# The last block of a mixture-of-experts stage taken out of its loops, on one Trainium2 core

## Chip, cores and metric

One core of one Trainium2 chip. The metric is the device time of one execution in microseconds (us), the median of several runs; lower is better.

## What is computed

```python
x = x + attn(layernorm(x), ...)          # gated linear attention; x is (2, 1024, 256)
h = layernorm(x).reshape(2048, 256)
probs = softmax(h @ router_w.T)          # 8 experts
w = top_p_weights(probs, 0.9)            # largest probabilities up to 0.9 in sum, others 0
for e in range(8):                       # inner width 512
    g = silu(h @ gate_w[e].T)
    u = h @ up_w[e].T
    out += (g * u @ down_w[e].T) * w[:, e:e+1]
x = x + out
```

The kernel computes each expert only for the tokens that have a weight for it. Matmul operands are split into a high part (float32r) and a low part, and three products are added.

## The kernel before

The attention stage takes the first 150 us or so and is not touched. It leaves the normalised token rows, with the eight weights of each behind them, in a table in HBM, and x in the output.

**Routing and blocks.** Each expert's tokens are listed in `flat`, in blocks of 256 tokens (two tiles of 128). An expert has at least 3 blocks (`MINB`); places without a token point at rows past the table, which a scatter leaves out. `starts` holds in entries 0 to 8 the first block of each expert and the number of all blocks; each engine reads these to registers (`value_load`, a TENSOR_LOAD with checks behind it). In this run there are 25 blocks, 0 to 24; the last expert has blocks 22, 23 and 24.

**One block** passes these steps, each on its engine, with semaphores between them:
- GpSimd, `gather(b)` (L313): two indirect DMAs (L316) bring 128 rows each into `xg`. It runs 3 blocks ahead (`AHEAD`).
- VectorE, `take` (L971) copies the rows to `xcur`; `vec_weights` copies the weights.
- TensorE, `turn_x` (L1362): 4 transposes into the PSUM bank `pX`.
- ScalarE writes the high part `xhi` (L582), VectorE the low part `xlo` (`vec_x`, L981).
- TensorE, `gate_half` and `up_half` for each half h of the inner width (256 of 512): 12 matmuls each (`hidden`, L1344 to L1346), to `pG[h]` and `pU[h]`, one bank each, in two column ranges c of 256. One semaphore at the end of the twelve.
- ScalarE, `take_gate_half` (L551): silu into `gact[h]`. VectorE, `vec_hid` (L1001): the product into `hid[h]` (in the trace both tiles are called masked). ScalarE, `take_hid` (L558): high part `hhi[h]`. VectorE, `vec_hid_low` (L1006): low part `hlo[h]`. Each is one instruction of 512 columns.
- TensorE, `down_half` (L1379 to L1381): 12 matmuls that add half h into `pY`, one bank (`pVY`) that holds both output tiles u side by side; the outer loop is u.
- ScalarE, `sum_out` (L561): waits for `scatter_turn`, copies the block's tokens to `idx_s` (L564), waits for the down matmuls and writes both tiles, times their weights, to `ybuf` (L568). One semaphore (`y_tile_d`) after both.
- GpSimd, `scatter(b)` (L322): two indirect DMAs (L328) that add `ybuf` into the output in HBM.

**Order on TensorE** (`pe_block(j)`, L1385): gate 0, up 0, down half 1 of block j - 1, gate 1, up 1, `turn_x(j + 1)`, down half 0 of block j. So the second down half of the last block stands behind all loops (L1417), and `sum_out` of the last block as well (L605).

**Order on GpSimd**: for b from 1 to the number of blocks - 1, `gather(b + 3)` and then `scatter(b)`. A scatter first waits until scatter b - 1 has landed (L323), then gives ScalarE the turn to write `idx_s` (`scatter_turn`), waits for index and buffer and issues its two DMAs. The gathers for blocks 25 to 27 are issued too, and block 25 is transposed and split, with no use of the results.

**Order on VectorE** (`vec_block(j)`, L1010): half 0, weights, half 1's product, `vec_x(j + 1)`, half 1's low part, `take(j + 2)`, the index of gather j + 3. **On ScalarE** (`act_block(j)`, L572): gate half 0, high part 0, `sum_out(j)` for block j - 1, gate half 1, `xhi` of block j + 1, high part 1.

**Loops.** Each engine has the blocks of an expert as two unrolled blocks (b0, b0 + 1) and a loop from b0 + 2 to b1. Experts go in pairs; the first and the last pair are unrolled, the two between them are a loop. Weights of the next expert are split during an expert's first two blocks. SyncE waits at the end for all scatters (L251); then a drain and a barrier of all engines end the program (L58).

Of the kernel before, what the change touches and what calls it, by code (L numbers as in the profile page):

```python
# [5 lines left out]
def gla_moe_layer(nc, x, Wq, Wk, Wkg1, Wkg2, bkg2, Wv, Wg, bg, Wo, rw, gate_w, up_w, down_w, out):  # L6
# [14 lines left out]
    F32 = mybir.dt.float32  # L21
# [3 lines left out]
    P = 128  # L25
# [32 lines left out]
    with ExitStack() as ctx:  # L58
        def sb(name, shape, dt=F32):
            return ctx.enter_context(nc.sbuf_tensor(name, shape, dt))  # L60

        def sem(name):
# [44 lines left out]
        starts = sb("starts", [P, E + 1], I32)  # L107
# [9 lines left out]
        ybuf = sb("ybuf", [P, 2 * D])  # L117

# [43 lines left out]

            "turn_pool scatter_turn turn_vec turn_act all_done "
# [3 lines left out]

        pG = (pS[:, 0:2 * B], pQK); pU = (pS[:, 2 * B:4 * B], pGate); pXT = pX; pY = pVY
# [86 lines left out]
        def _(e):  # L255
# [80 lines left out]
            n_blocks = e.value_load(starts[0:1, E:E + 1], min_val=MINB * E, max_val=MAXB * E)  # L336
            with e.Fori(1, n_blocks) as b:
                gather(b + AHEAD)
                scatter(b)

        @block.scalar
        def _(e):
# [243 lines left out]

            def act_pair(pr, first, more):
                for q in range(2):
                    ei = 2 * pr + q
                    b0 = e.value_load(starts[0:1, bass.ds(ei, 1)], min_val=MINB, max_val=MAXB * E) if not (first and q == 0) else 0  # L590
                    b1 = e.value_load(starts[0:1, bass.ds(ei + 1, 1)], min_val=MINB, max_val=MAXB * E)
                    opening = first and q == 0
                    part = lambda m: (ei + 1, 1 - q, m)
                    split = more or q == 0
                    act_block(b0, opening, ((part(0),), (part(1),)) if split else ((), ()))
                    act_block(b0 + 1, False, ((part(2),), ()) if split else ((), ()))
                    with e.Fori(b0 + 2, b1) as j:
                        act_block(j, False)
# [5 lines left out]
            n_blocks = e.value_load(starts[0:1, E:E + 1], min_val=MINB * E, max_val=MAXB * E)  # L604
            sum_out(n_blocks)  # L605

        @block.vector
        def _(e):
# [355 lines left out]
            e.memset(starts[:, 0:1], 0).then_inc(S["starts_d"], 1)  # L964
            e.tensor_copy(starts[:, 1:E + 1], src[:]).then_inc(S["starts_d"], 1)
# [63 lines left out]

            def vec_pair(pr, first, more):  # L1030
                for q in range(2):
# [5 lines left out]
                    part = lambda m: (ei + 1, 1 - q, m)  # L1037
                    vec_block(ei, b0, first and q == 0, lists, list_at=None if last else b1,
# [21 lines left out]
        def _(e):  # L1060
# [289 lines left out]
            def gate_half(j, q, h, first):  # L1350
                if not first:
                    e.wait_ge(S[f"gact_d{h}"], j)
                hidden(pG[h], q, 0, h, f"g_ps{h}")
# [45 lines left out]

            def pe_pair(pr, first, more):  # L1400
                for q in range(2):
                    ei = 2 * pr + q
                    b0 = e.value_load(starts[0:1, bass.ds(ei, 1)], min_val=MINB, max_val=MAXB * E) if not (first and q == 0) else 0
                    b1 = e.value_load(starts[0:1, bass.ds(ei + 1, 1)], min_val=MINB, max_val=MAXB * E)
                    e.wait_ge(S["wlo_d"], 3 * ei + 3)
                    pe_block(b0, q, 1 - q, first and q == 0, ei + 1 if more or q == 0 else None)
                    pe_block(b0 + 1, q, q, False)
                    with e.Fori(b0 + 2, b1) as j:
                        pe_block(j, q, q, False)
# [6 lines left out]
            n_blocks = e.value_load(starts[0:1, E:E + 1], min_val=MINB * E, max_val=MAXB * E)  # L1416
            down_half(n_blocks - 1, 1, 1, "y_tile_ps")  # L1417
# [33 lines left out]
```

## Time and profile before

| | us |
|---|---|
| runs | 414.85, 415.22, 417.3 |
| median | 415.22 |
| profiled execution, its own time | 415.95 |
| its span in the profile | 414.2 |
| TensorE busy in the span | 382.6 (92%) |

Times in the rows further down are microseconds from the start of the span. PE is a TensorE matmul, PEld a TensorE weight load (it overlaps PE), DVE is VectorE, ACT is ScalarE, POOL is GpSimd, SP is SyncE; a name with q (POOLq) is that engine's sequencer. L568 is line 568 of the kernel. A matmul's end is modelled. A DMA_INDIRECT row shows the instruction on GpSimd, not its data on the way. In a timeline row the brackets hold how long the engine had been idle before and what ended that.

### The profile page before, as it was taken

To read this page: it belongs to the slowest core of one execution; us is meant where nothing else is said; L and a number is where in the kernel's file an instruction comes from. 1 tells how busy PE (TensorE), PEld (TensorE's weight loads), DVE (VectorE), ACT (ScalarE), POOL (GpSimd) and SP (SyncE) were. 2 spreads that over 40 slices of the span, in tenths; PEclk is the share of its full clock that TensorE was granted. 3 is DMA by queue.
4 is the path that set the end of the run, shared out by engine and by line. 5 is a ranking of instruction groups with operands and counts; after the bars stand their busy time and mean duration, and the time that the engine had idled before them with its cause. 6 is when DMAs were issued, how large, how long until landed. Compare 5 with 4: busy or idle time off the path is not lost.

```text
span 414.2 us, 9189 instructions
## 1 busy us (share of the span) xinstructions
PE 382.6 (92%) x3271; PEld 347.8 (84%) x3272; DVE 273.6 (66%) x606; ACT 206.6 (50%) x436; POOL 152.7 (37%) x137
## 2 busy tenths in 40 slices
PE   6999999999996875999999999999999999999970
PEld 6777777778774764999999999999999999999960
DVE  4799889779678684674684776754684774663430
ACT  3765776775673410444644545443554635534330
POOL 4000000000012003265555575555565564755553
PEclk9999999999999998899999999999999999999995
DMA  5801011011060301038246265283137254333332
GB/s 168 304 2 53 2 51 51 0 51 51 0 203 2 107 2 54 26 55 219 48 87 179 46 171 98 46 216 58 24 64 214 48 136 120 59 56 58 56 62 29
DMA packets 29198, 33.94 MB, mean 82 GB/s; under 512 B 5926, under 2 KB 23280, under 8 KB 29168
## 3 DMA queue, kind: packets, MB, share of 16 engines
q0 software_dynamic: 9888, 13.39, 18.9%
q1 hardware_dynamic: 17296, 19.08, 13.7%
q10 hardware_dynamic: 1984, 1.08, 0.9%
q8 instruction: 17, 0.28, 0.3%
q14 instruction: 13, 0.11, 0.1%
HBM read 23.33 MB, written 10.95 MB: 83 GB/s over the span
## 4 chain that ended last, share of the span: by engine, by line
PE 83%; DVE 6%; issue 3%; ACT 3%; DMA 2%; POOL 1%; POOLq 1%; DVEq 0%; ACTq 0%
PE pS L1344 7%; PE pS L1346 6%; PE pS L1345 6%; PE pVY L1379 5%; PE pQG L1344 5%; PE pQG L1345 5%; PE pQG L1346 5%; PE pVY L1380 5%; PE pVY L1381 5%; PE pS L1115 4%; PE pVY L1064 3%; PE pX L1366 3%; PE pQG L1069 2%; PE pO L1183 2%; PE pX L1218 2%
## 5 line engine op out<-in xcount | busy, mean ns | idle before, releaser
L328 POOL DMA_INDIRECT out_dram<-ybuf,idx_s x50 | 84.9, 1699 | 61.7 <-ACT ybuf L568 49.7
L316 POOL DMA_INDIRECT xg<-token_rows,idx_g x56 | 58.8, 1050 | 72.7 <-DVE idx_g L949 35.5
L1344 PE MATMUL pS<-xhi,whi 128*128 128x256 f32 x200 | 60.1, 301 | 2.4 <-DVE xlo L981 2.4
L1379 PE MATMUL pVY<-whi,hhi 128*128 128x256 f32 x200 | 59.1, 296 | 0.6 <-DVE hlo L1006 0.6
L1346 PE MATMUL pS<-xhi,wlo 128*128 128x256 f32 x200 | 57.5, 287 | 0.0
L1345 PE MATMUL pS<-xlo,whi 128*128 128x256 f32 x200 | 57.3, 286 | 0.0
L1344 PE MATMUL pQG<-xhi,whi 128*128 128x256 f32 x200 | 56.5, 283 | 0.0
L1380 PE MATMUL pVY<-wlo,hhi 128*128 128x256 f32 x200 | 56.4, 282 | 0.0
L1381 PE MATMUL pVY<-whi,hlo 128*128 128x256 f32 x200 | 56.3, 282 | 0.0
L1345 PE MATMUL pQG<-xlo,whi 128*128 128x256 f32 x200 | 56.3, 282 | 0.0
L1346 PE MATMUL pQG<-xhi,wlo 128*128 128x256 f32 x200 | 56.2, 281 | 0.0
L558 ACT ACTIVATE hhi<-masked 128x512 fp32r<-128x512 f32 x50 | 31.5, 630 | 44.8 <-DVE masked L1001 44.3
L1006 DVE TENSOR_TENSOR hlo<-masked,hhi 128x512 fp32r<-128x512 f32 x50 | 34.4, 688 | 19.1 <-ACT hhi L558 18.9
L1344 PEld LDWEIGHTS pS<-xhi,whi 128*128 128x128 f32 x200 | 38.7, 194 | 7.1 <-DVE xlo L981 5.4
L300 POOL TENSOR_TENSOR ties<-ties,earlier 128x640 f32<-128x640 f32 x1 | 1.5, 1536 | 116.8 <-DVE ties L661 116.8
L1345 PEld LDWEIGHTS pS<-xlo,whi 128*128 128x128 f32 x200 | 38.9, 194 | 0.0
L1346 PEld LDWEIGHTS pS<-xhi,wlo 128*128 128x128 f32 x200 | 38.8, 194 | 0.0
L1379 PEld LDWEIGHTS pVY<-whi,hhi 128*128 128x128 f32 x200 | 37.8, 189 | 0.8 <-DVE hlo L1006 0.8
L1380 PEld LDWEIGHTS pVY<-wlo,hhi 128*128 128x128 f32 x200 | 37.8, 189 | 0.0
L1344 PEld LDWEIGHTS pQG<-xhi,whi 128*128 128x128 f32 x200 | 37.8, 189 | 0.0
L1381 PEld LDWEIGHTS pVY<-whi,hlo 128*128 128x128 f32 x200 | 37.7, 189 | 0.0
L1345 PEld LDWEIGHTS pQG<-xlo,whi 128*128 128x128 f32 x200 | 37.7, 189 | 0.0
(227 smaller groups left out, 875.9 us busy)
## 6 DMA issues: line engine op xcount, KB each, us to landing
raw<-in_L_ffn_gate_w_dram SPq DMA_DIRECT2D x8, 512.0 KB, 3.9
raw<-in_L_ffn_up_w_dram SPq DMA_DIRECT2D x8, 512.0 KB, 5.2
raw<-in_L_ffn_down_w_dram SPq DMA_DIRECT2D x8, 512.0 KB, 6.2
out_dram<-x SPq DMA_DIRECT2D x7, 256.0 KB, 2.1
token_rows<-x2n SPq DMA_DIRECT2D x7, 256.0 KB, 2.2
xs<-in_L_attn_x_dram SPq DMA_DIRECT2D x2, 768.0 KB, 7.0
xg<-token_rows,idx_g POOLq DMA_INDIRECT x56, 2.8
out_dram<-ybuf,idx_s POOLq DMA_INDIRECT x50, 3.9
```

The costliest lines, as they stand in the source:

```text
L316: e.indirect_dma_start(out=xg[:, u, :], out_offset=None, in_=rows[:, :], in_offset=bass.IndirectOffsetOnAxis(ap=idx_g[:, u:u + 1], axis=0) ...
L328: e.indirect_dma_start(out=sums[:, :], out_offset=bass.IndirectOffsetOnAxis(ap=idx_s[:, u:u + 1], axis=0), in_=ybuf[:, u * D:(u + 1) * D], ...
L558: e.activation(hhi[h][:], hid[h][:], ACT.Copy).then_inc(S[f"hhi_d{h}"], 1)
L1006: e.tensor_tensor(hlo[h][:], hid[h][:], hhi[h][:].bitcast(F32), ALU.subtract).then_inc(S[f"hlo_d{h}"], 1)
L1064: last = e.matmul(dst, lhs(k), rhs(k), start=(k == 0), stop=(k == KD - 1))
L1115: last = e.matmul(to[:, u, r], k_inv[rows_of, b, :], q_pair[rows_of, :, b, :], start=True, stop=True, skip_group_check=True)
L1344: e.matmul(out_c, whi[q][:, w], xhi[:, x], start=(k == 0), stop=False)
L1345: e.matmul(out_c, whi[q][:, w], xlo[:, x], start=False, stop=False)
L1346: last = e.matmul(out_c, wlo[q][:, w], xhi[:, x], start=False, stop=(k == KD - 1))
L1379: e.matmul(y, hhi[h][:, x], whi[q][:, w], start=opens, stop=False, skip_group_check=True)
L1380: e.matmul(y, hhi[h][:, x], wlo[q][:, w], start=False, stop=False, skip_group_check=True)
L1381: last = e.matmul(y, hlo[h][:, x], whi[q][:, w], start=False, stop=ends, skip_group_check=True)
```

## The change

The last block is taken out of the loops on every engine.

- `starts` gets one more entry, the number of blocks minus 1 (the last block); VectorE writes it with one more instruction in the routing stage. Each engine but SyncE reads it.
- Last expert: ScalarE and VectorE loop over its blocks from b0 up to the last block, which is not among them; TensorE has b0 unrolled and loops from b0 + 1. Then comes the last block in functions of its own (`act_last`, `vec_last`, `pe_last`).
- The last block has no transposes, no `xhi` and `xlo`, no weight copy, no `take` and no gather index for blocks behind it. GpSimd's loop ends one earlier, so gather 27 is gone; gathers 25 and 26 stay.
- Half 1's up matmuls go in two parts of six, each into a bank of its own (`pGate`, `pO`) and with its own semaphore. Product, high part and low part of half 1 follow in two instructions of 256 columns each.
- The down matmuls of both halves are in one piece, with the loops turned: u is the innermost of h, c and u. Each output tile has its own bank (`pVY`, `pZ`), its own half of a new buffer `ybuf_last`, its own semaphore and its own scatter, which waits for that tile alone. The index comes from a new tile `idx_last`, written by ScalarE ahead. The last scatter does not wait for the landing of the one before.

```diff
@@ -107 @@
-starts = sb("starts", [P, E + 1], I32)
+starts = sb("starts", [P, E + 2], I32)
@@ -118 @@
+ybuf_last = sb("ybuf_last", [P, 2 * D]); idx_last = sb("idx_last", [P, 2], U32)
@@ -163 @@
+    "last_up_ps last_hid_d last_hhi_d last_hlo_d last_y_ps last_y_d "
@@ -168 @@
+pUpLast = (pGate[:, 0:B], pO[:, 0:B]); pYLast = (pVY[:, 0:D], pZ[:, 0:D])
@@ -335, GpSimd @@
     e.wait_ge(S["starts_d"], 2)
-    n_blocks = e.value_load(starts[0:1, E:E + 1], min_val=MINB * E, max_val=MAXB * E)
-    with e.Fori(1, n_blocks) as b:
+    last_block = e.value_load(starts[0:1, E + 1:E + 2], min_val=MINB * E - 1, max_val=MAXB * E - 1)
+    with e.Fori(1, last_block) as b:
         gather(b + AHEAD)
         scatter(b)
+    for u in range(2):
+        e.wait_ge(S["last_y_d"], u + 1)
+        e.indirect_dma_start(out=sums[:, :], out_offset=bass.IndirectOffsetOnAxis(ap=idx_last[:, u:u + 1], axis=0),
+                             in_=ybuf_last[:, u * D:(u + 1) * D], in_offset=None, compute_op=ALU.add,
+                             bounds_check=TOK - 1, oob_is_err=False).then_inc(S["scattered"], 16)
@@ -587, ScalarE @@
+    def act_last(j):
+        take_gate_half(j, 0)
+        take_hid(j, 0, False)
+        sum_out(j)
+        take_gate_half(j, 1)
+        e.activation(idx_last[:], flat[:, bass.ds(2 * j + 2, 2)], ACT.Copy)
+        e.wait_ge(S["y_tile_ps"], j)
+        for c in range(2):
+            e.wait_ge(S["last_hid_d"], c + 1)
+            cols = slice(c * B, (c + 1) * B)
+            e.activation(hhi[1][:, cols], hid[1][:, cols], ACT.Copy).then_inc(S["last_hhi_d"], 1)
+        e.wait_ge(S["wtile_d"], j + 1)
+        for u in range(2):
+            e.wait_ge(S["last_y_ps"], u + 1)
+            e.activation(ybuf_last[:, u * D:(u + 1) * D], pYLast[u], ACT.Copy, scale=wtile[:, u:u + 1]).then_inc(S["last_y_d"], 1)
@@ -594, act_pair @@
+            if not split:
+                last_block = e.value_load(starts[0:1, E + 1:E + 2], min_val=MINB * E - 1, max_val=MAXB * E - 1)
+                with e.Fori(b0, last_block) as j:
+                    act_block(j, False)
+                act_last(last_block)
+                return
@@ -604, ScalarE @@
-    n_blocks = e.value_load(starts[0:1, E:E + 1], min_val=MINB * E, max_val=MAXB * E)
-    sum_out(n_blocks)
@@ -964, VectorE @@
     e.memset(starts[:, 0:1], 0).then_inc(S["starts_d"], 1)
+    e.tensor_scalar(starts[:, E + 1:E + 2], src[:, E - 1:E], -1.0, None, ALU.add)
     e.tensor_copy(starts[:, 1:E + 1], src[:]).then_inc(S["starts_d"], 1)
     e.wait_ge(S["starts_d"], 2)
@@ -1030, VectorE @@
+    def vec_last(ei, j):
+        vec_hid(j, 0)
+        vec_hid_low(j, 0)
+        block_weights(ei, j, False)
+        e.wait_ge(S["gact_d1"], j + 1)
+        for c in range(2):
+            e.wait_ge(S["last_up_ps"], c + 1)
+            cols = slice(c * B, (c + 1) * B)
+            e.tensor_tensor(hid[1][:, cols], gact[1][:, cols], pUpLast[c], ALU.mult).then_inc(S["last_hid_d"], 1)
+        for c in range(2):
+            e.wait_ge(S["last_hhi_d"], c + 1)
+            cols = slice(c * B, (c + 1) * B)
+            e.tensor_tensor(hlo[1][:, cols], hid[1][:, cols], hhi[1][:, cols].bitcast(F32), ALU.subtract).then_inc(S["last_hlo_d"], 1)
@@ -1037, vec_pair @@
+            if last:
+                last_block = e.value_load(starts[0:1, E + 1:E + 2], min_val=MINB * E - 1, max_val=MAXB * E - 1)
+                with e.Fori(b0, last_block) as j:
+                    vec_block(ei, j, False, lists)
+                vec_last(ei, last_block)
+                return
@@ -1400, TensorE @@
+    def pe_last(j, q):
+        e.wait_ge(S["xlo_d"], j + 1)
+        gate_half(j, q, 0, False)
+        up_half(j, q, 0, False)
+        down_half(j - 1, q, 1, "y_tile_ps")
+        gate_half(j, q, 1, False)
+        e.wait_ge(S["hid_d1"], j)
+        for c in range(2):
+            for k in range(KD):
+                x = slice(k * B, (k + 1) * B)
+                at = WN + k * I + (2 + c) * P
+                e.matmul(pUpLast[c], whi[q][:, at:at + P], xhi[:, x], start=(k == 0), stop=False)
+                e.matmul(pUpLast[c], whi[q][:, at:at + P], xlo[:, x], start=False, stop=False)
+                last = e.matmul(pUpLast[c], wlo[q][:, at:at + P], xhi[:, x], start=False, stop=(k == KD - 1))
+            last.then_inc(S["last_up_ps"], 1)
+        e.wait_ge(S["y_tile_d"], j)
+        e.wait_ge(S["hlo_d0"], j + 1)
+        for h in range(2):
+            for c in range(2):
+                if h == 1:
+                    e.wait_ge(S["last_hlo_d"], c + 1)
+                at = 2 * WN + (2 * h + c) * D
+                for u in range(2):
+                    x = slice(c * B + u * P, c * B + (u + 1) * P)
+                    opens, ends = h == 0 and c == 0, h == 1 and c == 1
+                    e.matmul(pYLast[u], hhi[h][:, x], whi[q][:, at:at + D], start=opens, stop=False, skip_group_check=True)
+                    e.matmul(pYLast[u], hhi[h][:, x], wlo[q][:, at:at + D], start=False, stop=False, skip_group_check=True)
+                    last = e.matmul(pYLast[u], hlo[h][:, x], whi[q][:, at:at + D], start=False, stop=ends, skip_group_check=True)
+                    if ends:
+                        last.then_inc(S["last_y_ps"], 1)
@@ -1405, pe_pair @@
+            if not (more or q == 0):
+                last_block = e.value_load(starts[0:1, E + 1:E + 2], min_val=MINB * E - 1, max_val=MAXB * E - 1)
+                pe_block(b0, q, 1 - q, False)
+                with e.Fori(b0 + 1, last_block) as j:
+                    pe_block(j, q, q, False)
+                pe_last(last_block, q)
+                return
@@ -1416, TensorE @@
-    n_blocks = e.value_load(starts[0:1, E:E + 1], min_val=MINB * E, max_val=MAXB * E)
-    down_half(n_blocks - 1, 1, 1, "y_tile_ps")
```

## Rows read from the trace of the kernel before

**Rows 1.** Chain of waits, shares; a stretch: us, busy by engine, clock, DMA.

```profile
PE 83%; DVE 6%; issue 3%; ACT 3%; DMA 2%; POOL 1%; POOLq 1%; DVEq 0%; ACTq 0%
...
169.00:404.00 235.00, 230.91 (x1969) 225.70 (x1967) 146.26 (x282) 113.32 (x220) 133.89 (x98) 1.00 0.44 94
```

**Rows 2.** Line 58, the program's end: count, ns min/median/max, first and last start.

```profile
L58 POOLq DRAIN  x1: 9420/9420/9420, 404.5 to 404.5; - x1
L58 SPq DRAIN  x1: 7/7/7, 409.7 to 409.7; - x1
```

**Rows 3.** Timeline of GpSimd, 396 to 407 us: start, us, what, idle before.

```profile
396.25 1.62 POOL L328 DMA_INDIRECT out_dram<-ybuf,idx_s  x1 [2.25 <-ACT ybuf L568]
398.18 1.58 POOL L328 DMA_INDIRECT out_dram<-ybuf,idx_s  x1 [0.30 <-issue]
400.98 1.02 POOL L316 DMA_INDIRECT xg<-token_rows,idx_g  x1 [1.22 <-DVE idx_g L949]
...
404.07 1.62 POOL L328 DMA_INDIRECT out_dram<-ybuf,idx_s  x1 [0.81 <-issue]
406.00 1.58 POOL L328 DMA_INDIRECT out_dram<-ybuf,idx_s  x1 [0.31 <-issue]
```

**Rows 4.** Timeline of TensorE: start of block 22, end of block 24.

```profile
371.36 0.19 PEld L1344 LDWEIGHTS pS<-xhi,whi 128*128 128x128 f32 x1 [0.18 <-DVE xlo L981]
...
396.99 0.28 PE L1346 MATMUL pQG<-xhi,wlo 128*128 128x256 f32 x1
397.11 0.60 PE L1366 MATMUL pX<-ident,xcur 128*128 128x128 f32 x4
...
398.85 0.28 PE L1381 MATMUL pVY<-whi,hlo 128*128 128x256 f32 x1
399.72 0.39 PE L1379 MATMUL pVY<-whi,hhi 128*128 128x256 f32 x1 [0.59 <-DVE hlo L1006]
...
401.14 0.28 PE L1381 MATMUL pVY<-whi,hlo 128*128 128x256 f32 x1
```

**Rows 5.** Timeline of ScalarE, 394 to 403 us.

```profile
394.52 0.82 ACT L568 ACTIVATE ybuf<-pVY,wtile 128x256 f32<-128x256 f32 x2
395.88 0.60 ACT L551 ACTIVATE masked<-pQG 128x512 f32<-128x512 f32 x1 [0.54 <-PE pQG L1346]
397.74 0.60 ACT L582 ACTIVATE xhi<-pX 128x512 fp32r<-128x512 f32 x1 [1.26 <-PE pX L1366]
...
402.34 0.82 ACT L568 ACTIVATE ybuf<-pVY,wtile 128x256 f32<-128x256 f32 x2
```

**Rows 6.** Timeline of VectorE: routing stage, block 22, block 24.

```profile
159.73 0.43 DVE L976 COPY xcur<-xg 128x528 f32<-128x528 f32 x1 [2.83 <-DMA xg<-token_rows,idx_g]
...
374.61 0.69 DVE L1001 TENSOR_TENSOR masked<-masked,pS 128x512 f32<-128x512 f32 x1 [2.28 <-PE pS L1346]
...
397.38 0.69 DVE L1001 TENSOR_TENSOR masked<-masked,pQG 128x512 f32<-128x512 f32 x1 [1.43 <-PE pQG L1346]
```

**Rows 7.** Groups by form: count, busy us, mean ns of one, idle before.

```profile
L729 DVE TENSOR_TENSOR wq_lo<-wq,wq_hi 128x256 fp32r<-128x256 f32 x1 | 0.4, 419 | 0.0
...
L394 ACT ACTIVATE wq_hi<-wq 128x256 fp32r<-128x256 f32 x1 | 0.4, 400 | 0.0
```

**Rows 8.** TensorE's sequencer, by line: reads of starts, their checks, the blocks' loop.

```profile
L1403 PEldq TENSOR_LOAD <-starts x7: 298/302/313, 190.2 to 369.4; - x7
...
L1404 PEldq SEQ_ASSERT  x8: 18/18/28, 161.1 to 370.6; - x8
...
L1408 PEldq COMPARE_BRANCH  x9: 67/74/217, 190.1 to 397.0; - x9
```

**Rows 9.** Pieces of the chain of waits: start, us, what.

```profile
286.17 0.54 issue
...
398.18 3.82 DMA out_dram<-ybuf,idx_s
```

**Rows 10.** Chain of waits in block 0: one matmul's step.

```profile
167.48 0.21 PE pS L1345
```

## The prediction

> **What bounds the kernel now.** I read the chain of waits first, by its shares: 83% of the span hangs on TensorE [rows 1]. From 169 to 404 us TensorE is busy for 230.9 of 235 us at the granted clock 1.00 [rows 1], and 2.6 of the 4.1 us left idle lie behind its last matmul (401.14 + 0.28 to 404). The change touches one block only, the last of 25, so what counts is the end of the trace, where TensorE has stopped and the chain has moved elsewhere. I read that end backwards.
>
> The span of 414.2 us ends with GpSimd's drain: it begins at 404.55, lasts 9.42 us, and so ends at 413.97 [rows 2]. SyncE, which waits for the landings of all scatters, is through at 409.7 and waits for the drain as well. Ahead of that come GpSimd's own instructions [rows 3]: scatter 23 starts at 396.25 and 398.18, gather 27 at 400.98, scatter 24 at 404.07 and 406.00. The end of the last one (407.58) is 6.39 us before the end of the drain, and the landing 4.3 us before it. So the question is: how much earlier does the second half of scatter 24 start, and does the tail of 8.2 us (406.00 to 414.2) ride along?
>
> What holds scatter 24 to 404.07? Two strands. TensorE: the up matmuls of block 24 end with a start at 396.99, the four transposes for a block 25 that does not exist follow at 397.11, then the first half of the down matmuls (last start 398.85), then 0.59 us of idling until the low part of the hidden values is there, then twelve more, the last at 401.14 [rows 4]. GpSimd: ScalarE may not write the index of scatter 24 until scatter 23 has landed, because GpSimd gives the turn only then. ScalarE therefore writes the output buffer at 402.34 instead of 401.14 + 0.31 = 401.45 [rows 5]. The 0.31 is from the transposes: last start about 397.43, end 397.71, ScalarE at 397.74. GpSimd starts 0.91 us after the buffer is ready: 394.52 + 0.82 = 395.34, then 396.25 [rows 3, 5].
>
> **The change part by part, in the last block.** Times stand on the clock of the profiled execution (span 414.2, its own time 415.95; the median is 415.22, 0.73 lower). Ahead of block 22 code and waits stay as they are.
>
> 1. *Transposes gone.* The down matmuls can follow the last up matmul by one step of 0.12 us, at 397.11. Their first half ends with a start at 397.11 + 11 x 0.12 = 398.42 instead of 398.85: 0.43 us.
>
> 2. *Up result in two parts, nothing between them on VectorE and ScalarE.* Up part 0 has its last start six matmuls before 396.99, at 396.28. VectorE starts 0.39 after a last matmul's start (396.99, 397.38) [rows 4, 6], so at 396.67, just after the gate activation that ends at 395.88 + 0.60 = 396.48. A VectorE operation of 256 columns takes 0.42 and a ScalarE copy of that size 0.40 [rows 7], against 0.69 for 512 columns. Product 0: 396.67 to 397.09. High part 0 on ScalarE: 397.17 to 397.57. Product 1: 397.38 to 397.80, high part 1: 397.88 to 398.28. Low part 0: 397.71 (VectorE starts the next one 0.09 before the end of the one before) to 398.13. Low part 1: 398.32 to 398.74. TensorE wants part 0 at its 13th down matmul, 398.54, and part 1 at its 19th, 399.25. Both are there, by 0.4 and 0.5 us. The gap of 0.87 from 398.85 to 399.72 shrinks to one step of 0.12, and the slow first matmul behind a wait (0.11 over the step) goes too: 0.86 us. With 1, TensorE's last start is 399.85, 1.29 earlier.
> How much is the splitting itself worth? Undivided, but without the transposes' copy in ScalarE's queue, the low part would be ready near 399.5 and TensorE would stand some 1.0 us. If instead part 0 is seen no earlier than part 1 (at 397.38), the low part 0 is ready at 398.75, and it costs 0.2.
>
> 3. *Each output tile has its own bank, buffer and scatter.* With the order of the loops turned, tile 0 is ready three matmuls before tile 1: last start 399.49. ScalarE starts at 399.80 and needs 0.46 (one of the two in 0.82), ends at 400.26, and GpSimd starts at 400.26 + 0.91 = 401.17. It is free by then: the second half of scatter 23 ends at 398.18 + 1.58 = 399.76. That is 0.36 from the three matmuls and 0.36 from the second copy, which now lies beside the first scatter.
>
> 4. *No gather 27 and no wait for scatter 23.* Without them, the old order of work would have let scatter 24 start at 401.45 + 0.83 + 0.91 = 403.19 instead of 404.07: 0.88 us.
>
> The sum is 1.29 + 0.36 + 0.36 + 0.88 = 2.89 us (404.07 to 401.18). The second half follows by 1.93 as before (404.07, 406.00): its wait for tile 1 is over at about 400.6. GpSimd issues it while the first half runs. So it starts at 403.11, and the tail of 8.2 us rides along.
>
> 5. *Costs.* The last expert reads a third value from `starts` on each engine. Two reads with their checks take TensorE's sequencer from 369.4 to 370.6, some 0.6 each [rows 8]. TensorE's first weight load of block 22 comes at 371.36, set by VectorE's low part of x [rows 4]. A third read ends near 371.25, and the matmuls have then still to be issued. That is between 0 (hidden) and 0.6 (all of it exposed); I take 0.1, as the times nearly meet. VectorE idles 2.28 us before its first work on block 22 [rows 6], and three reads of some 0.6 fit in that; ScalarE waits there for the same kind of matmul and takes its place ahead of VectorE's, so I put both at 0, and at the 0.6 of one read if that is wrong. In the routing stage VectorE gets one instruction of one column; it stands idle there for 2.83 us before it can take the first gather [rows 6], so 0. Were that cover gone it would cost what its neighbours do, 0.1 to 0.2. The six new semaphores and the index copy on ScalarE (0.2, in its idle time) I put at 0. The loop with one more block in it per engine costs at most a jump back under that same wait.
>
> Net gain: 2.9 - 0.1 = 2.8 us. Span 411.4, profiled execution 413.15, median **412.4 us**, 0.7% faster.
>
> Bounds of what the trace does not show. The new wait before the first scatter: 0.91, or as little as 0.3, the gap between two indirect DMAs on GpSimd (gain 3.4), or, with the same 0.91 paid before the second half too, 0.6 worse (gain 2.2). The drain: it rides along in full, or it holds some work for the gather pair ahead of it; nothing here says how the 4.3 us after the landing divide, so at the outside four transfers share them and two fewer would save 2.2.
>
> **A jump's price.** TensorE's one stop at the start of an expert that the chain of waits shows is 0.54 us at 286.17, where the loop over pairs of experts jumps back [rows 9]. The jump inside an expert (nine branches for eight experts, so one taken [rows 8]) shows no such stop. 
> - *GpSimd and TensorE each stop once at the new last body (0.54 each), or the second scatter pays its own 0.6.* For it: the code behind GpSimd's loop is new, and each scatter now waits for itself. Against it: exits of loops showed nothing. With both 0.54: gain 2.8 - 1.1 = 1.7, 413.5.
> - *The tail shortens too.* For it: the drain ends 4.3 us after the last landing, and the gathers have gone from ahead of it. Against it: they were issued at 400.98 and some 1.3 later, and the last scatter began 3.7 after that. Gain 2.8 + 2.2 = 5.0: 410.2.
> - *Slower: the clock falls in the last block.* At the lower of the two levels (1.2 GHz) matmuls come 0.21 apart instead of 0.12 [rows 10], so 0.09 each. The last block has 72: 6.5 us, net 2.8 - 6.5 = 3.7 slower, 418.9. It decides from 31 matmuls at the low level. Before, TensorE stood 0.59 in this very block and the clock stayed at 1.00 up to 404 [rows 1]; in the new order it stands less. The low level at block 0 followed several us without matmuls. Hardly likely.
> - *It does not do what it says: the tail is set by something else.* If the drain ended by a clock of its own, or scatter 24's data still went behind scatter 23's landing and more, the gain would be under 1: 414.7. Against it: scatter 23 has landed at 398.18 + 3.82 = 402.0 [rows 9], before the descriptors of scatter 24 are written (402.8).
>
> **How the numbers follow.** Forecast 0.68, loops and second wait 0.14, shorter tail 0.11, no effect 0.04, slower clock 0.03. A measurement of this kernel tells about 1% from no change (4.15 us; the three runs before spread over 2.4). Faster by over 1% means under 411.1: the shorter tail, and a little of the forecast's edge with the 0.3 for the wait: 0.13. Slower by over 1%: part of the clock's case, 0.02. Within 1%: 0.85. The range goes from 410.8 (toward the shorter tail, with the spread of the median) to 414.2 (past the loops' case).
>
> **What would show it.** In the changed profile: no transposes behind the last up matmuls; TensorE's matmuls of the last block 0.12 apart without a gap, the last some 1.3 us nearer to the last up matmul (2.86 after it, not 4.15); two VectorE products of 0.42; GpSimd's last two scatters 4.2 and 6.1 us after the last up matmul's start (before: 7.1 and 9.0); GpSimd's drain ending 6.4 us after the last scatter's end. Wrong would be: a stop of TensorE before the 13th or 19th down matmul, more than 1 us from buffer to scatter, a drain that is longer by what the scatter gained, or a first block of the last expert that begins over 0.3 us late.

## The result: 412.13 us, 0.73% faster

| | before | changed |
|---|---|---|
| median of 7 runs, us | 415.07 | 412.13 |
| lowest to highest | 414.64 to 417.3 | 411.93 to 412.93 |
| profiled execution, span | 415.95, 414.2 | 412.01, 410.3 |

The ratio is 0.9927, with a 95% interval of 0.9907 to 0.9946: faster, and within 1%, as forecast (412.4, gain 2.8; measured 2.9). The two profiled executions lie 3.9 apart, a full microsecond more than the medians. That microsecond lies ahead of block 22 and is taken up at the end; the last block has to be read by distances inside it.

The shares of the chain of waits, from the changed kernel's page, against [rows 1]:

```profile
PE 87%; DVE 4%; ACT 3%; issue 2%; POOL 1%; DMA 1%; POOLq 1%; DVEq 0%; ACTq 0%
```

TensorE has gone from 83 to 87%. Two of the four points are the change: before, the chain left TensorE at 393.0 us for the detour by scatter 23, its landing and gather 27; now it stays on TensorE until tile 0's last down matmul (398.80). The other two are this one execution's, for two more profiles of the same kernel (below) show 85%. The end of TensorE's work, from the changed kernel's timeline, against [rows 4] (a line of the new down matmuls is L1475 to L1477, of the new up matmuls L1461 to L1463):

```profile
395.60 0.28 PE L1463 MATMUL pQG<-xhi,wlo 128*128 128x256 f32 x1
...
396.31 0.28 PE L1463 MATMUL pO<-xhi,wlo 128*128 128x256 f32 x1
396.43 0.28 PE L1475 MATMUL pVY<-whi,hhi 128*128 128x256 f32 x1
...
397.73 0.28 PE L1477 MATMUL pZ<-whi,hlo 128*128 128x256 f32 x1
397.85 0.28 PE L1475 MATMUL pVY<-whi,hhi 128*128 128x256 f32 x1
...
398.56 0.28 PE L1475 MATMUL pVY<-whi,hhi 128*128 128x256 f32 x1
...
398.80 0.28 PE L1477 MATMUL pVY<-whi,hlo 128*128 128x256 f32 x1
...
399.15 0.28 PE L1477 MATMUL pZ<-whi,hlo 128*128 128x256 f32 x1
```

No transposes, no stop: the step is 0.12 us from the last up matmul (396.31) to the last down matmul (399.15), 2.84 us where it was 4.15. Tile 0 (pVY) is complete three matmuls earlier, with the start at 398.80. What lets TensorE go on is on VectorE and ScalarE, against [rows 5, 6]:

```profile
396.01 0.42 DVE L1068 TENSOR_TENSOR masked<-masked,pQG 128x256 f32<-128x256 f32 x1 [1.04 <-PE pQG L1463]
...
396.53 0.97 ACT L606 ACTIVATE hhi<-masked 128x256 fp32r<-128x256 f32 x2 [0.64 <-DVE masked L1068]
...
396.62 0.42 DVE L1068 TENSOR_TENSOR masked<-masked,pO 128x256 f32<-128x256 f32 x1 [0.19 <-PE pO L1463]
...
396.98 0.98 DVE L1072 TENSOR_TENSOR hlo<-masked,hhi 128x256 fp32r<-128x256 f32 x2
...
399.17 0.47 ACT L610 ACTIVATE ybuf_last<-pVY,wtile 128x256 f32<-128x256 f32 x1 [1.67 <-PE pVY L1477]
399.55 0.47 ACT L610 ACTIVATE ybuf_last<-pZ,wtile 128x256 f32<-128x256 f32 x1
```

The products begin 0.41 and 0.31 us after the last up matmul of their part (395.60, 396.31) and take 0.42 each; the copies and the low parts are merged pairs. The last low part ends at 396.98 + 0.98 = 397.96, while TensorE wants it at 398.56. ScalarE starts on tile 0 at 399.17, 0.37 behind its last matmul's start, and on tile 1 while GpSimd is being set going. GpSimd, against [rows 3], and the drains, against [rows 2]:

```profile
395.57 1.63 POOL L332 DMA_INDIRECT out_dram<-ybuf,idx_s  x1 [2.21 <-ACT ybuf L577]
397.50 1.58 POOL L332 DMA_INDIRECT out_dram<-ybuf,idx_s  x1 [0.30 <-issue]
400.43 1.57 POOL L346 DMA_INDIRECT out_dram<-ybuf_last,idx_last  x1 [1.34 <-ACT ybuf_last L610]
402.30 1.55 POOL L346 DMA_INDIRECT out_dram<-ybuf_last,idx_last  x1 [0.30 <-issue]
```

```profile
L58 POOLq DRAIN  x1: 9291/9291/9291, 400.7 to 400.7; - x1
L58 SPq DRAIN  x1: 7/7/7, 405.8 to 405.8; - x1
```

From the last up matmul's start, the second half of the last scatter is at 5.99 us (before: 9.01) and the end of the drain at 13.7 (before: 17.0). One row says that something was lost on the way. TensorE's first weight load of block 22, from the timeline, VectorE's low parts of x for blocks 22 and 23 around it, and TensorE's third read:

```profile
369.58 0.69 DVE L1011 TENSOR_TENSOR xlo<-pX,xhi 128x512 fp32r<-128x512 f32 x1 [0.31 <-ACT xhi L591]
...
370.68 0.19 PEld L1394 LDWEIGHTS pS<-xhi,whi 128*128 128x128 f32 x1 [0.55 <-DVE xlo L1011]
...
379.18 0.69 DVE L1011 TENSOR_TENSOR xlo<-pX,xhi 128x512 fp32r<-128x512 f32 x1 [0.31 <-ACT xhi L591]
```

```profile
L1488 PEldq TENSOR_LOAD <-starts x1: 521/521/521, 369.6 to 369.6; - x1
...
L1488 PEldq SEQ_ASSERT  x1: 18/18/18, 370.4 to 370.4; - x1
```

VectorE's low parts of x for the same two blocks in the kernel before:

```profile
370.61 0.69 DVE L981 TENSOR_TENSOR xlo<-pX,xhi 128x512 fp32r<-128x512 f32 x1 [0.31 <-ACT xhi L582]
...
379.88 0.69 DVE L981 TENSOR_TENSOR xlo<-pX,xhi 128x512 fp32r<-128x512 f32 x1 [0.31 <-ACT xhi L582]
```

The low part is ready at 370.27 (369.58 + 0.69), and TensorE begins at 370.68, 0.41 later. Before it began 0.06 later (371.30 and 371.36), so the first block of the last expert starts 0.35 us late, and TensorE idles 0.55 where it idled 0.18 [rows 4]. The two low parts are 9.60 apart; before they were 9.26 apart (unrounded).

### The profile page after: what moved, and what is told of

The parts are those of the page before. It is cut to its first block, busy times and chain, and to the rows that moved or that the text cites. A ratio compares the mean times of both kernels' runs of the same rounds, so it can differ in the third digit from the quotient of the medians.

```text
span 410.3 us, 9172 instructions
## 1 busy us (share of the span) xinstructions
PE 383.5 (93%) x3267; PEld 348.8 (85%) x3268; DVE 272.8 (66%) x605; ACT 206.3 (50%) x436; POOL 149.9 (37%) x135
## 4 chain that ended last, share of the span: by engine, by line
PE 87%; DVE 4%; ACT 3%; issue 2%; POOL 1%; DMA 1%; POOLq 1%; DVEq 0%; ACTq 0%
PE pS L1394 7%; PE pS L1395 6%; PE pS L1396 6%; PE pVY L1429 6%; PE pQG L1394 5%; PE pQG L1395 5%; PE pQG L1396 5%; PE pVY L1430 5%; PE pVY L1431 5%; PE pS L1165 4%; PE pVY L1114 3%; PE pS L1126 3%; PE pX L1416 3%; PE pQG L1119 2%; PE pO L1233 2%
## 5 line engine op out<-in xcount | busy, mean ns | idle before, releaser
L332 POOL DMA_INDIRECT out_dram<-ybuf,idx_s x48 | 81.2, 1691 | 61.6 <-ACT ybuf L577 50.7
L320 POOL DMA_INDIRECT xg<-token_rows,idx_g x54 | 56.6, 1048 | 71.2 <-issue 35.8
L1429 PE MATMUL pVY<-whi,hhi 128*128 128x256 f32 x192 | 56.7, 295 | 0.0
L1394 PE MATMUL pQG<-xhi,whi 128*128 128x256 f32 x196 | 55.2, 282 | 0.0
L1396 PE MATMUL pQG<-xhi,wlo 128*128 128x256 f32 x196 | 55.0, 280 | 0.0
L1430 PE MATMUL pVY<-wlo,hhi 128*128 128x256 f32 x192 | 54.2, 282 | 0.0
L1431 PE MATMUL pVY<-whi,hlo 128*128 128x256 f32 x192 | 54.1, 282 | 0.0
L560 ACT ACTIVATE masked<-pS 128x512 f32<-128x512 f32 x25 | 15.0, 599 | 44.5 <-PE pS L1396 44.5
L1396 PEld LDWEIGHTS pQG<-xhi,wlo 128*128 128x128 f32 x196 | 36.9, 188 | 0.0
L1429 PEld LDWEIGHTS pVY<-whi,hhi 128*128 128x128 f32 x192 | 36.3, 189 | 0.0
```

What stands on the lines that cost most here:

```text
L320: e.indirect_dma_start(out=xg[:, u, :], out_offset=None, in_=rows[:, :], in_offset=bass.IndirectOffsetOnAxis(ap=idx_g[:, u:u + 1], axis=0) ...
L332: e.indirect_dma_start(out=sums[:, :], out_offset=bass.IndirectOffsetOnAxis(ap=idx_s[:, u:u + 1], axis=0), in_=ybuf[:, u * D:(u + 1) * D], ...
L560: e.activation(gact[h][:], pG[h], ACT.Silu).then_inc(S[f"gact_d{h}"], 1)
L1394: e.matmul(out_c, whi[q][:, w], xhi[:, x], start=(k == 0), stop=False)
L1396: last = e.matmul(out_c, wlo[q][:, w], xhi[:, x], start=False, stop=(k == KD - 1))
L1429: e.matmul(y, hhi[h][:, x], whi[q][:, w], start=opens, stop=False, skip_group_check=True)
```

## The experiments

Distances are from the start of the last up matmul of block 24 ("U"), read in each profile. Medians of different measurements differ by up to 0.8 us for one and the same kernel (412.13, 412.91, 412.20 for the changed one), so a row decides where the effect is under a microsecond.

| kernel | median, us | last down matmul | last scatter, halves | drain ends |
|---|---|---|---|---|
| before | 415.07 | U + 4.15 | U + 7.09, 9.01 | U + 16.98 |
| changed (first profile) | 412.13 | 2.84 | 4.12, 5.99 | 13.72 |
| changed again | 412.91 | 2.84 | 4.12, 5.99 | 13.83 |
| changed, third | 412.20 | 2.84 | 4.12, 5.99 | 13.60 |
| third read early | 412.46 | 2.84 | 4.12, 5.99 | 13.81 |
| half 1 whole | 413.68 | 4.03 | 5.30, 7.17 | 14.97 |
| wait for landing | 413.88 | 2.85 | 5.83, 7.70 | 15.47 |
| tiles together | 413.52 | 2.84 | 4.84, 6.70 | 14.65 |
| transposes back | 413.58 | 3.87 | 5.15, 7.02 | 14.82 |
| GpSimd waits | 414.07 | 2.84 | 4.12, 5.99 | 14.95 |
| tile 0 first | 411.96 | 2.84 | 3.76, 5.63 | 13.32 |
| tile 0 first, again | 412.32 | 2.84 | 3.76, 5.63 | 13.38 |
| memset behind | 412.00 | 2.84 | 3.76, 5.63 | 13.56 |

**The changed kernel again**, unchanged, as the measure.

> The changed kernel once more, as the measure for the experiments beside it. Both theories: 412.1 us, 0.7% under the kernel before; in its profile the last scatter starts 6.0 us after the last up matmul's start (9.0 before), and GpSimd's drain ends 6.15 us after the end of that scatter.

Its local distances repeat to 0.01 us up to the last scatter, its time does not: 412.91.

**The third read**, here on TensorE, and likewise on ScalarE and VectorE:

```diff
+            last_block = e.value_load(starts[0:1, E + 1:E + 2], min_val=MINB * E - 1, max_val=MAXB * E - 1)
             turn_x(0)
             pe_pair(0, True, True)
...
                     if not (more or q == 0):
-                        last_block = e.value_load(starts[0:1, E + 1:E + 2], min_val=MINB * E - 1, max_val=MAXB * E - 1)
```

> The third read of starts is moved on TensorE, ScalarE and VectorE from the start of the last expert to the start of the expert stage, where TensorE waits some 3.6 us for the first gather. Theory (the read is what makes block 22 longer): VectorE's low parts of x for blocks 22 and 23 stand 9.25 us apart instead of 9.60, all else in the last block as in the changed kernel, 0.35 us off the time: 411.8. Rival (the new loop, one unrolled block fewer, makes the 0.35): still 9.60, 412.1.

VectorE's low parts of blocks 22 and 23 in its timeline:

```profile
370.82 0.69 DVE L1011 TENSOR_TENSOR xlo<-pX,xhi 128x512 fp32r<-128x512 f32 x1 [0.31 <-ACT xhi L591]
...
380.09 0.69 DVE L1011 TENSOR_TENSOR xlo<-pX,xhi 128x512 fp32r<-128x512 f32 x1 [0.31 <-ACT xhi L591]
```

They are 9.27 apart (9.26 unrounded), as in the kernel before. In this stage the theory holds: the read costs 0.35 us, and the loop nothing. (The reads of three engines were moved together; the stop in TensorE's rows above shows that its own is the one that counts.) The median (412.46) doesn't show it against 412.91 and 412.13, and there is more behind that than the spread. Near block 0, in this kernel:

```profile
161.88 1.22 DVE L728 TENSOR_TENSOR place_hot<-place_i,iota_b 128x1024 f16<-128x1024 int32 x1
161.97 1.95 POOL L320 DMA_INDIRECT xg<-token_rows,idx_g  x1 [0.30 <-issue]
...
167.23 0.43 DVE L1006 COPY xcur<-xg 128x528 f32<-128x528 f32 x1 [4.13 <-DMA xg<-token_rows,idx_g]
```

And in the changed kernel beside it ("changed again"):

```profile
162.22 1.28 DVE L728 TENSOR_TENSOR place_hot<-place_i,iota_b 128x1024 f16<-128x1024 int32 x1
162.24 0.95 POOL L320 DMA_INDIRECT xg<-token_rows,idx_g  x1 [0.30 <-issue]
...
165.18 0.44 DVE L1006 COPY xcur<-xg 128x528 f32<-128x528 f32 x1 [1.68 <-DMA xg<-token_rows,idx_g]
```

With the reads early, a VectorE operation of the routing starts 0.09 us ahead of the second half of a gather and not 0.02. That half then takes GpSimd 1.95 us instead of 0.95, and VectorE gets its rows 2 us later. It is so in all four profiles with the reads early, and in none of the nine others (at most 0.03 ahead, 0.95). From block 0's low part of x to block 2's it takes 21.26 us here and 20.59 beside it. So the move gives back 0.35 at block 22 and costs 0.67 at the start. Why a lead of 0.09 us does this is not taken apart here.

**Half 1 whole.**

```diff
-                    last.then_inc(S["last_up_ps"], 1)
+                up_half(j, q, 1, False)
...
-                    e.activation(hhi[1][:, cols], hid[1][:, cols], ACT.Copy).then_inc(S["last_hhi_d"], 1)
+                e.activation(hhi[1][:], hid[1][:], ACT.Copy).then_inc(S["last_hhi_d"], 1)
...
-                    e.tensor_tensor(hid[1][:, cols], gact[1][:, cols], pUpLast[c], ALU.mult).then_inc(S["last_hid_d"], 1)
+                e.tensor_tensor(hid[1][:], gact[1][:], pU[1], ALU.mult).then_inc(S["last_hid_d"], 1)
...
-                    e.tensor_tensor(hlo[1][:, cols], hid[1][:, cols], hhi[1][:, cols].bitcast(F32), ALU.subtract).then_inc(S["last_hlo_d"], 1)
+                e.tensor_tensor(hlo[1][:], hid[1][:], hhi[1][:].bitcast(F32), ALU.subtract).then_inc(S["last_hlo_d"], 1)
```

> Half 1 of the last block undivided: twelve up matmuls with one semaphore, product, high and low part as one instruction of 512 columns each; all else as changed. Theory (the two parts hide the elementwise chain): product from 0.39 after the last up matmul's start, low part ready 2.5 after it, TensorE stands about 1 us before its 13th down matmul; last down matmul 4.0 after the last up instead of 2.84, both scatters 1.1 to 1.2 later, 413.2. Rival (the gain was the transposes and the wait alone, the split is hidden behind GpSimd): scatters at most 0.2 later, 412.2.

TensorE in its timeline, from U (396.31) on:

```profile
396.31 0.28 PE L1390 MATMUL pQG<-xhi,wlo 128*128 128x256 f32 x1
...
397.74 0.28 PE L1463 MATMUL pZ<-whi,hlo 128*128 128x256 f32 x1
398.93 0.39 PE L1461 MATMUL pVY<-whi,hhi 128*128 128x256 f32 x1 [0.91 <-DVE hlo L1066]
...
400.34 0.28 PE L1463 MATMUL pZ<-whi,hlo 128*128 128x256 f32 x1
```

The stop is 0.91 long (0.59 before), and the last down matmul comes 4.03 after the last up. So without the split, taking the transposes out alone leaves TensorE at 4.03 instead of 4.15: their 0.43 us come back as a longer stop, since the low part of half 1 is what ends it either way. Both scatters are 1.18 later. GpSimd hides none of it.

**The wait for scatter 23.**

```diff
+            e.wait_ge(S["scattered"], 768)
             for u in range(2):
                 e.wait_ge(S["last_y_d"], u + 1)
```

> The last scatter waits again until scatter 23 has landed (a wait for 24 x 32 on GpSimd ahead of it); no gather 27, all else as changed. Theory: scatter 23 lands 3.8 us after its second half starts (near 401.3 in the changed profile), GpSimd needs 0.8 from there, so the last scatter starts near 402.1 instead of 400.43: 1.7 us, 413.8. Rival (the landing is over before tile 0 is ready, what cost time before was gather 27 in front): not over 0.3, 412.4.

U and GpSimd in its timeline:

```profile
396.68 0.29 PE L1464 MATMUL pO<-xhi,wlo 128*128 128x256 f32 x1
...
402.51 1.56 POOL L347 DMA_INDIRECT out_dram<-ybuf_last,idx_last  x1 [3.06 <-DMA out_dram<-ybuf,idx_s]
```

The scatter starts at U + 5.83 instead of 4.12: 1.71 us, as expected. The row names the landing as what ended the idle time. In this order the landing of scatter 23 would be the bound, more than it was before (0.88 in my sum), because the rest got earlier and the landing did not. A changed kernel that keeps gather 27 alone was not run.

**The tiles together.**

```diff
-                e.wait_ge(S["last_y_d"], u + 1)
+                e.wait_ge(S["last_y_d"], 2)
...
-                    e.wait_ge(S["last_y_ps"], u + 1)
+                    e.wait_ge(S["last_y_ps"], 2)
```

> Own banks and buffers stay, but ScalarE starts on the output only when both tiles are complete, and both scatters wait for both. Theory: 0.36 us for tile 1's three matmuls and 0.37 for the second copy come back ahead of the first scatter: it starts 4.85 us after the last up matmul's start instead of 4.12, its second half 6.72 instead of 5.99, 0.73 more time. Rival (GpSimd's 0.8 from buffer to scatter overlaps the second copy): not over 0.4 later.

U and the scatter in its timeline:

```profile
396.36 0.28 PE L1463 MATMUL pO<-xhi,wlo 128*128 128x256 f32 x1
...
401.20 1.56 POOL L346 DMA_INDIRECT out_dram<-ybuf_last,idx_last  x1 [2.06 <-ACT ybuf_last L610]
```

The scatter starts 0.72 later (U + 4.84 against 4.12), the sum of three matmuls and one copy. Nothing of the copy hides in GpSimd's start.

**The transposes back.**

```diff
                     last.then_inc(S["last_up_ps"], 1)
+                turn_x(j + 1)
...
+                e.wait_ge(S["last_up_ps"], 2)
+                e.wait_ge(S["xT_ps"], j + 2)
+                e.activation(xhi[:], pXT[:], ACT.Copy).then_inc(S["xhi_d"], 1)
...
+                vec_x(j + 1)
```

> The four transposes of the block that does not exist, its xhi on ScalarE and its xlo on VectorE are put back into the last block, in the old places; all else as changed. Theory (they cost their own time on TensorE and their copies stand in the way of the low part): transposes 0.43, and low part 0 is ready near 2.1 us after the last up matmul's start where TensorE wants it at 1.95, low part 1 near 2.6: last down matmul 3.4 to 3.8 after the last up instead of 2.84, 0.6 to 1.0 more time. Rival (only the transposes count): 3.27, 0.43 more.

U, the transposes and the 13th down matmul in TensorE's timeline:

```profile
396.45 0.28 PE L1467 MATMUL pO<-xhi,wlo 128*128 128x256 f32 x1
396.57 0.60 PE L1420 MATMUL pX<-ident,xcur 128*128 128x128 f32 x4
...
398.91 0.39 PE L1480 MATMUL pVY<-whi,hhi 128*128 128x256 f32 x1 [0.33 <-DVE hlo L1076]
```

U is 396.45 here. The 13th down matmul starts at 398.91, U + 2.46, against 397.85 - 396.31 = 1.54 in the changed kernel: 0.92 later, of which 0.43 are the transposes' own and 0.49 the wait for low part 0, behind `xlo` on VectorE. The slow first matmul behind that wait adds 0.1. The last down matmul is at U + 3.87, 1.03 later. So with the split in place, the transposes for nobody cost 1.03; without it 0.12 (half 1 whole, 4.03, against the kernel before, 4.15, which differ in little else on TensorE). The split with the transposes left in gives 0.28 (4.15 against 3.87). The two parts of the change need each other: together they give 1.31.

**GpSimd waits for the landings before its drain.**

```diff
                                      bounds_check=TOK - 1, oob_is_err=False).then_inc(S["scattered"], 16)
+            e.wait_ge(S["scattered"], 32 * last_block + 32)
```

> GpSimd waits for the landings of all scatters before it goes to its drain; all else as changed. Theory A (the 6.2 us from the end of the last scatter to the end of the drain are work of GpSimd on the DMAs, going on whether or not a drain waits for it): the end is as in the changed kernel, 13.7 to 13.8 us after the last up matmul's start. Theory B (the drain itself takes its 4.2 us only once it is reached and the DMAs are done): the same end too, but the drain row is 4.2 long. Rival C (a drain behind a finished DMA is short): end about 10 after the last up matmul, 3.5 us or more off the time.

Line 58 in its trace:

```profile
L58 SPq DRAIN  x1: 7/7/7, 408.4 to 408.4; - x1
L58 POOLq DRAIN  x1: 5379/5379/5379, 408.5 to 408.5; - x1
```

None of the three was right. The drain, reached only when all scatters have landed, lasts 5.38 us of its own, and the end comes at U + 14.95, 1.1 to 1.4 later than with the drain reached at once. The measure for it is the start of SyncE's drain, because SyncE waits for the landings of all scatters. GpSimd's drain ends 5.47 us behind that here. In the eleven profiles of the changed kernel and its variants where it is reached at once it ends 4.21 us behind it (4.29 in the kernel before). So the end follows the landing to 0.01 us: the 6.2 us behind the last scatter are what is left of the landing and then 4.21 us of drain, and a drain that is reached only after the landing takes 1.26 us more.

**A memset ahead of the drain** (in the kernel with tile 0 first).

```diff
+            e.memset(zrow[:, 0:1], 0.0).then_inc(S["filled"], 1)
```

> The kernel of b1 with one small GpSimd memset (one column of a tile no longer in use) behind the last scatter, before the drain. Theory (the drain's time is the clearing up of the indirect DMAs and starts with whatever comes behind them): the memset is late or long and the drain is shorter by as much, the end stays 13.3 to 13.4 us after the last up matmul's start. Rival (the drain has a fixed price from where it is reached, as e6 hinted with 5.4 behind the landing): the memset runs at once (within 0.5 us of the scatter's end) and the end moves by its own time, under 0.3.

GpSimd's last two instructions in its timeline:

```profile
405.13 1.55 POOL L346 DMA_INDIRECT out_dram<-ybuf_last,idx_last  x1 [0.30 <-issue]
406.10 0.69 POOL L349 MEMSET zrow<- 128x1 f32 x1
```

The memset is done 0.1 us behind the scatter (406.10 + 0.69, the scatter's end 405.13 + 1.55 = 406.68), so other work of GpSimd isn't held up behind the DMAs. The drain's end is 0.2 later, but that is not the memset's time: SyncE's drain starts 0.2 later as well (U + 9.34 against 9.11 and 9.17 in the same kernel without it), and the 4.21 us behind it stay. The theory of a clearing up that starts with whatever comes next is out; of the rival, the memset that runs at once holds, and its own time does not show in the end. What the drain does in its 4.21 us stays open.

**Tile 0 first: a better version?** With the third read early, and

```diff
-                for h in range(2):
-                    for c in range(2):
-                        ...
-                        for u in range(2):
+                steps = [(0, c, u) for u in range(2) for c in range(2)] + [(1, c, u) for u in range(2) for c in range(2)]
+                for h, c, u in steps:
```

> The third read of starts early (as in e1) and the down matmuls of the last block in another order: half 0 of tile 0, half 0 of tile 1, half 1 of tile 0 (both parts), half 1 of tile 1. Theory (GpSimd's two scatters in a row set the end, so tile 0 is worth bringing forward and tile 1 has 1.5 us to spare): tile 0's last matmul starts 2.13 us after the last up instead of 2.49, the scatters at 3.76 and 5.63 instead of 4.12 and 5.99, 0.36 less than e1 and 0.70 less than the changed kernel. Rival (low part 1 is not there at the 16th matmul, 1.9 after the last up): a stop of TensorE, less than 0.2 gained.

U and GpSimd in its timeline:

```profile
396.61 0.28 PE L1463 MATMUL pO<-xhi,wlo 128*128 128x256 f32 x1
...
400.37 1.56 POOL L346 DMA_INDIRECT out_dram<-ybuf_last,idx_last  x1 [0.99 <-ACT ybuf_last L610]
402.24 1.55 POOL L346 DMA_INDIRECT out_dram<-ybuf_last,idx_last  x1 [0.30 <-issue]
```

Scatters at U + 3.76 and 5.63, to the hundredth as expected, and blocks 22 and 23 at 9.24: from block 22 on 0.7 us less of path than the changed kernel. The ratio to the kernel before is 0.9906 (0.9883 to 0.9928). So it was run again beside the changed kernel.

> The kernel of b1 again, beside the changed kernel on one chip. Theory: its local gain (scatters 0.36 earlier, block 22 0.35 shorter) shows in the time: 0.7 us under the changed kernel. Rival (the spread between executions, by where the clock falls near block 0, is larger than that): medians within 0.3 of each other or crossed.

> The changed kernel beside it: 412.1 to 412.9, last scatter's second half 5.99 us after the last up matmul's start.

Medians 412.32 and 412.20, ratios 0.9924 and 0.9926: crossed, as the rival had it, though the rows repeat (U + 3.76 and 5.63 against 4.12 and 5.99). The lowest runs are 410.99 and 411.80. From block 22 on the path is 0.7 us shorter (39.66, 39.73 and, with the memset, 39.90 us from block 22's low part to the end of the drain, against 40.31 to 40.54). But this kernel reads `starts` early as well and pays for it at block 1: from block 0's low part to block 2's 20.93 and 20.91 us, against 20.58 in the changed kernel beside it. That the time is shorter is not shown. Tile 0 first with the reads left at the last expert was not run.

## Why the prediction was right, step by step

The measure for the whole is the distance from VectorE's low part of x for block 22 to the end of the drain, which holds every part of the change but the one-column instruction in the routing stage: 43.36 us before, 40.45, 40.54 and 40.31 in the three profiles of the changed kernel. The mean gain is 2.93 (2.8 forecast), and the medians' 2.94 agrees.

- *Transposes and the split* (1.29): measured 1.31. The note that the split alone is worth about 1.0 holds (1.18).
- *Tile 0 early and one copy less ahead of the scatter* (0.72): measured 0.72.
- *No wait for the landing, no gather 27* (0.88): by the rows 0.83. ScalarE began on the output 1.20 us after the last down matmul's start before (402.34 - 401.14) and begins 0.37 after tile 0's last now. The landing and the gather were not taken apart: with the wait put back, without the gather, it costs 1.71.
- *GpSimd from buffer to scatter* (0.91): measured 400.43 - (399.17 + 0.47) = 0.79. *From half to half* (1.93): 1.87. Both a little better: the second half of the scatter is at U + 5.99 where the sum had 6.12, 3.02 earlier than before and not 2.89.
- *The third read* (0.1): mis-sized. It costs 0.35. The row shows 0.52 us for this read (0.51 to 0.55 in all eight profiles that have it there), not the 0.30 of the two ahead of it; why is open. Its checks end at 370.45, 0.18 behind the low part (370.27), where my sum had them 0.05 ahead of it (371.25 against 371.30). TensorE's first weight load follows 0.23 later, and I had let that issue time out of the 0.1. The cost lay inside the bounds I gave (0 to 0.6), but my own sign of being wrong, a first block over 0.3 us late, is there. That the total came out is partly luck: the line above gives back 0.13, and the next one some 0.2.
- *The tail rides along*: 6.38 us from the last scatter's end to the drain's end before, 6.06 to 6.29 in the changed kernel, and 6.14 to 6.39 in the experiments that leave the drain alone. The mean of the changed kernel is 0.2 shorter, mostly by an earlier landing. The rival of a tail shorter by 2.2 is out: the gathers' absence is worth at most the spread.
- *The rival of stops at the new last bodies* is out as well: behind its first matmul no step in TensorE's rows of the last block is over 0.13, and GpSimd starts faster behind its loop (0.79 after the buffer) than in it (0.92). The Trainium skill (Runtime: NRT & Kernel Launch, section Instruction fetch mechanics) says that prefetch is sequential and that a taken branch out of what is held stalls; that code which is only fallen into shows no stop agrees with it. The price of 0.54 that I read off 286.17 is not the jump's alone, though. One of the reads of `starts` there lasts 0.59 us, the longest on its line in the kernel before (0.31 in the median); it starts at 285.43, its checks end at 286.35, and TensorE's first weight load follows at 286.68. So that stop too is at least in part a read at a stage's start, the very cost that I then put at 0.1.
- *The slower rival, the clock*: the granted clock is 1.00 through the last block; TensorE stands less there than before. *The last rival*, that the end is set by something else, fell with the first row of the table.

## What to carry to other kernels

At the end of this kernel nothing hid any more: count the path from the last matmul to the last landing, and cut the last piece of work so that each engine gets its part early, with a bank, a buffer and a semaphore of its own. Look for work that the loops still do for an iteration that never comes, but don't expect its own length back: here the transposes gave 0.12 us alone and 1.03 with the split. A register read at a stage's start was on the path (0.35 us), because the matmuls before it were already queued. Moving it to where the engines wait anyway took that away, and with it went a loss of 0.3 to 0.7 us at another place, where two engines had shifted against each other by under 0.1 us. Look at the whole trace after such a move, and not only at the stage that it was made for.

## What was not expected of the hardware

**The drain.** GpSimd's drain ends this kernel, and it takes 5.4 us when it is reached with all scatters landed. Reached at once it ends 6.1 to 6.4 us behind the last scatter's instruction and 4.2 us behind the landing as SyncE sees it. So an earlier landing moves the end, and waiting ahead of the drain only costs. Every kernel here ends with a scatter from GpSimd; whether its drain is as long without one, no run shows.

**Where the profiles' extra microsecond came from.** A stretch of each kernel ahead of block 0 and at block 0, busy times by engine and granted clock in the order PE, PEld, DVE, ACT, POOL, clock, DMA, GB/s. The changed kernel:

```profile
141.00:150.00 9.00, 8.88 (x55) 8.42 (x54) 6.82 (x20) 2.12 (x3) 0.00 (x0) 0.62 0.15 26
158.00:168.00 10.00, 6.82 (x49) 6.44 (x50) 4.04 (x9) 1.27 (x3) 3.73 (x4) 0.66 0.17 49
```

The kernel before:

```profile
141.00:150.00 9.00, 6.34 (x60) 5.99 (x60) 6.62 (x20) 2.12 (x3) 0.00 (x0) 1.00 0.17 36
158.00:168.00 10.00, 6.18 (x37) 5.91 (x38) 3.42 (x8) 1.19 (x2) 3.06 (x4) 0.68 0.15 42
```

The two programs do the same there, but for one instruction of a column on VectorE. In the changed kernel's profiled execution the granted clock was down to 1.2 GHz for a part of the first stretch as well (0.62 as a mean, down from 142.3 to 149.1 us), in the other it stood at 1.00 there. Both were down for a part of the second, but the changed kernel from 159.3 to 166.2 and the one before from 161.6 to 168.5, which covers more of block 0; a matmul's step is 0.21 us there and 0.12 behind it. From block 0's low part of x to block 1's it took 10.35 us in the changed kernel and 11.00 in the one before. That is 0.65 of the microsecond; 0.17 came ahead of block 0 (its low part starts at 161.43 and 161.60) and 0.21 over the 21 blocks from 1 to 22 (197.80 and 198.01). Over the nine profiles with the reads not early, the first distance goes from 9.97 us, where the low stretch ends 3.9 us behind the start of block 0's low part, to 11.0, where it ends 6.4 to 6.9 behind. (The four with the reads early have 11.62 to 11.98, mainly by the gather described above.) From block 1 to block 22 it goes only from 197.55 to 198.03. Three of the profiled executions (GpSimd waits, tile 0 first again, memset behind) reach block 0 two microseconds late, at 163.6, with more stretches at the low level in the attention stage. Differences of that size between executions of one program fit the spread of its medians; a change worth under 1 us on this kernel is seen in its rows and not in its time.
